# First layer of a two-layer graph attention kernel: the end steps of a row tile at other places in four engines' programs

**Profile.** One profiled execution on the slowest core, in us unless ns is written; L12 is line 12 of the kernel. 1 busy time (PEld: TensorE's weight loads), 2 busy tenths in 40 slices (PEclk: granted clock), 3 DMA queues, 4 the chain that ended last, 5 costly groups with the idle time before them and its releaser, 6 DMA issues. The chain is left out here.

```text
span 5559.4 us, 80739 instructions
## 1 busy us (share of the span) xinstructions
PE 4964.3 (89%) x25172; PEld 2316.8 (42%) x25172; DVE 4574.5 (82%) x4559; ACT 3369.0 (61%) x5056; POOL 2860.2 (51%) x2960
## 2 busy tenths in 40 slices
PE   6798889888888888898888898949999999999998
PEld 4121111111211112121121121218888888888887
DVE  4898899999999989889999899956777777677775
ACT  2676777777767777677676776734444444444443
POOL 0877778778777787787777877830000000000000
PEclk9899999999999999999999999979999999999999
DMA  7654544445444444444444454349888888888883
GB/s 199 116 100 77 95 91 82 89 78 94 89 82 90 89 82 89 90 82 89 82 91 88 82 95 86 65 81 198 167 163 162 159 162 165 160 160 162 164 159 73
DMA packets 616572, 628.75 MB, mean 113 GB/s; under 512 B 27648, under 2 KB 603776, under 8 KB 616064
## 3 DMA queue, kind: packets, MB, share of 16 engines
q1 hardware_dynamic: 616064, 622.60, 59.3%
HBM read 605.55 MB, written 16.92 MB: 112 GB/s over the span
## 5 line engine op out<-in xcount | busy, mean ns | idle before, releaser
L1014 PE MATMUL l_acc<-l_W,V 128*64 128x512 f32 x8192 | 2057.4, 624 | 446.6 <-DVE l_W L782 360.6
L934 ACT ACTIVATE l_W<-l_ab,fac_t 128x512 f32<-128x512 f32 x2048 | 1358.1, 712 | 973.7 <-PE l_den L1016 946.8
L780 DVE SCALAR_TENSOR_TENSOR l_W<-l_W,l_gT 128x1536 f32<-128x1536 f32 x1024 | 1781.4, 1740 | 50.9 <-issue 24.4
L1304 PE MATMUL l_acc<-l_x,l_w 128*128 128x257 f32 x8192 | 1781.6, 380 | 44.1 <-DMA l_x<-x_dram 35.0
L1304 PEld LDWEIGHTS l_acc<-l_x,l_w 128*128 128x128 f32 x8192 | 1557.6, 190 | 268.2 <-issue 35.5
L1270 ACT ACTIVATE l_w<-l_at,neg_bound,sq 128x512 f32<-128x512 f32 x1024 | 777.8, 807 | 993.5 <-PE l_acc L1304 977.3
L1014 PEld LDWEIGHTS l_acc<-l_W,V 128*64 128x64 f32 x8192 | 507.9, 139 | 1916.7 <-DVE l_W L782 977.2
L867 POOL TENSOR_TENSOR adj_ring<-adj_ring,l_shown 128x1024 f32<-128x1024 f32 x512 | 1221.1, 2385 | 79.5 <-issue 8.5
L1016 PE MATMUL l_den<-l_W,fac_z 128*32 128x512 f32 x8192 | 1120.1, 617 | 0.8 <-issue 0.6
L859 POOL TENSOR_SCALAR l_W<-l_ab,fac_t 128x512 f32<-128x512 f32 x1024 | 717.1, 704 | 579.8 <-PE l_den L1016 526.1
L1208 DVE SCALAR_TENSOR_TENSOR l_w<-l_at,l_w 128x1024 f32<-128x1024 f32 x512 | 623.7, 1218 | 456.3 <-ACT l_w L1270 456.3
(11 more groups left out here) (116 smaller groups left out, 1134.3 us busy)
## 6 DMA issues: line engine op xcount, KB each, us to landing
adj_ring<-in_adj_dram SPq DMA_DIRECT2D x1024, 512.0 KB, 8.9
f_first<-in_adj_dram SPq DMA_DIRECT2D x32, 512.0 KB, 7.2
l_ab<-a_dram SPq DMA_DIRECT2D x48, 256.0 KB, 4.2
f_x_in<-in_x_dram SPq DMA_DIRECT2D x64, 128.0 KB, 4.2
E<-in_x_dram SPq DMA_DIRECT2D x64, 128.0 KB, 10.0
x_dram<-l_y SPq DMA_DIRECT2D x64, 128.0 KB, 2.1
l_x<-x_dram SPq DMA_DIRECT2D x16, 512.0 KB, 16.2
l_xn<-x_dram SPq DMA_DIRECT2D x16, 512.0 KB, 11.4
```

The source lines that it names most:

```text
L780: dve.scalar_tensor_tensor(out=w, in0=w, scalar=1.0, in1=g.unsqueeze(1).to_broadcast([P, HD, SUP]), op0=ALU.max, op1=ALU.mult)
L934: last = act.activation(W[:, c % RING, h, :], ab[:, h, :], ACT.Copy, scale=F.t[:, c, h:h + 1])
L1014: pe.matmul(acc[h // 2][half, :], V[:, c, h, :], W[:, c % RING, h, :], start=(c == 0), stop=(c == T - 1))
L1304: mm = pe.matmul(acc[b][it][:, 0:D + 1], w[:, g % RING, h * SUP + it * P:h * SUP + (it + 1) * P], X1[:, c, :], start=(c == 0), stop=(c == ...
```

**Starting point.**

| what | before |
|---|---|
| median of 3 runs | 5551.06 us |
| profiled execution, time / span | 5561.14 us / 5559.4 us |
| granted TensorE clock, mean of the core | 0.963 |
| PE busy | 4964.3 us (89%) |
| DVE busy | 4574.5 us (82%) |
| ACT busy | 3369.0 us (61%) |
| POOL busy | 2860.2 us (51%) |

**Reference program.**

```python
# x: 8192 x 256, adj: 8192 x 8192, f32; layer 0: 4 heads of 64; layer 1: one score per column
Wh = (h @ W).reshape(n, H, D)
e = jax.nn.leaky_relu(e_i[:, None, :] + e_j[None, :, :], NEG_SLOPE) + adj_bias[:, :, None]
e = jnp.where(mask, -jnp.inf, e)                       # mask: adj_bias == 0
alpha = jax.nn.softmax(e, axis=1)
out = elu(jnp.einsum('ijh,jhd->ihd', alpha, Wh).reshape(n, H * D))
x = _layernorm(x + out)                                # end of layer 0
...
scores = jnp.squeeze(inputs @ H_v, -1)                 # layer 1 starts from these
```

**Patch.** Six steps in the programs stand at other places; no operation, buffer or semaphore is added or taken away, and the distance of 11 steps between row tiles stays. Residual stands two steps earlier, stats, rstd and norm two later, score four later, and the store one later. In numbers of c for the first row tile, before: stats 17, residual 19, rstd 23, score 24, norm 25, store 28; after: residual 17, stats 19, rstd 25, norm 27, score 28, store 29. Normalise (7), elu_parts (13) and elu_exp (15) stay.

```diff
@@ SyncE
-                    if when(c, 28) is not None and not first:
-                        store_x1(s - 1, when(c, 28))
+                    if when(c, 29) is not None and not first:
+                        store_x1(s - 1, when(c, 29))
@@ VectorE
-                        for start, step in ((7, normalise), (17, stats), (24, score)):
+                        for start, step in ((7, normalise), (19, stats), (28, score)):
@@ GpSimd
-                        for start, step in ((13, elu_parts), (19, residual), (23, rstd)):
+                        for start, step in ((13, elu_parts), (17, residual), (25, rstd)):
@@ ScalarE
-                        for start, step in ((15, elu_exp), (25, norm)):
+                        for start, step in ((15, elu_exp), (27, norm)):
```

**Effect.** Faster: a run takes 3.7% less time than it did.

The changed kernel takes 5349.26 us (median of 4 runs, 5342.39 to 5350.09) against 5551.65 us for the kernel before: 202.4 us less, a ratio of 0.9632 with a 95% interval of 0.9615 to 0.9648. The profiled execution took 5350.09 us over a span of 5348.1 us.

The account below looks back on a forecast made before the run. The prediction took VectorE to set the first layer's pace, its wait for GpSimd's residual lying on the path. Against 5551.65 us before, 194 + 9 - 28 = 175 us less gave 5376 us, range 5345 to 5430.

Parts of the forecast that it names:

- The wait lies on the path: First layer, VectorE's wait before the statistics: it weighs on only afterwards, so the 194.1 us should go nearly whole.
- The term of 194 us: VectorE's wait before a row tile's statistics for GpSimd's residual, first layer: 194.1 us in 63 waits, gone nearly whole.
- the term of 9 us: VectorE's wait before the score, first layer: most of its 9.3 us should go, with the score four steps later.
- The 28 us taken off: First layer: deduction, given as 20 to 30 us, for GpSimd's exponential wait, VectorE's wait for ScalarE's products, TensorE's pace.
- the sum of 175 us: Whole kernel: predicted gain, 194 + 9 - 28 = 175 us.
- Two to three steps ahead, by program order: First layer: VectorE asks at step 17 for GpSimd's step 19 residual; GpSimd leads two to three steps, about 3.1 us wait per tile.
- The rival: GpSimd waits at the earlier residual, delaying masks; 3 us per tile move to VectorE's turn or weighting: about 5560 us; no separate chance.

**Why the prediction was right.**

**The main cause.** The gain is the wait of VectorE's statistics for GpSimd's residual. In the loop over super-tiles, which holds 60 of the 64 row tiles, it went from 180.5 us to nothing, and the kernel from 5551.65 to 5349.26 us. With the residual alone moved from step 19 to 17, and all else left, the kernel took 5364.17 us against 5562.1 us for the kernel before, run beside it (ratio 0.9645, against 0.9632 for the whole change), and the wait was gone. With everything moved but the residual it took 5369.43 us (0.9649), and the wait was gone as well. In these runs it was enough that the residual doesn't stand behind the statistics in step number; the further distance is a margin, and within the intervals of these three ratios it bought nothing that can be told.

**The wait lies on the path: right.** The prediction took the whole wait as a gain, since VectorE paces the layer and weighs on only afterwards. VectorE's idle time fell by 193.7 us, of which the wait is 180.7, and its busy time by 17.6; the span fell by their sum, 211.3 us. None of the wait came back elsewhere: no other idle time of VectorE grew by more than the 4.0 us before its turn. With the residual alone moved, the 180.5 us of waits went and the kernel took 197.9 us less.

**The term of 194 us: some 13 us too large.** Three of the 63 waits, 13.6 us, stand behind the loop, at the row tiles of the last super-tile. No place in the loop can help them, and the change doesn't touch that code. The same holds for the term of 9 us, the wait of the score for ScalarE's norm: all of it stands behind the loop, and it was 9.3 us after as before. A glance at when the waits happen would have told it.

**The 28 us taken off: wrong, none of the three came.** The prediction feared that GpSimd would stand at the earlier residual for ScalarE's exponential, that VectorE's wait for ScalarE's products would grow, and that TensorE would take over part of the pace. No wait of GpSimd for the exponential shows in the trace after; VectorE's wait for ScalarE's products was 22.9 us against 21.8; TensorE still stood 212.7 us for VectorE's second weighting. TensorE also had more room than was reckoned: the weightings of the first layer run from 171.6 to 3669.6 us of the span before, 3498 us and not some 3,410. Its granted clock, near the upper of its two levels (2.4 GHz) in both kernels, rose from 0.963 to 0.973 in the mean, and its mean matmul of the numerators shrank from 624 to 613 ns. The clock does not make the gain: the changed kernel with the residual moved to one step behind the statistics had 0.973 too, and took 5410.30 us.

**The term that was missing: the score, 23.5 us.** The prediction took operations at new places to cost what they cost at the old ones. The score is a multiply and sum of two tiles in SBUF; it took 1347 ns in the mean before and 979 ns after. The page before gave the clue, in one group whose mean hides two kinds. Two neighbours from the timeline of the kernel before:

```profile
2029.06 2.39 POOL L867 TENSOR_TENSOR adj_ring<-adj_ring,l_shown 128x1024 f32<-128x1024 f32 x1
...
2029.64 2.09 DVE L815 CUSTOM_DVE_ANT_0 l_ex<-l_y,hv 128x256 f32<-128x256 f32 x1
```

The score began 0.58 us into GpSimd's mask and ended 0.28 us after it. One that began 0.18 us ahead of a mask took 0.41 us (at 1992.29). Before, 39 of the 64 scores began under a mask and took 74.9 of the 86.2 us in all; after, 29, and 37.2 of 62.7 us. GpSimd's shorter instructions lengthen it too: after, 17 scores began under the clamp just ahead of the mask (line 865, 1.04 us) and took 14.8 us, up to 1.08 each. The Trainium skill, "SBUF — State Buffer", section "SBUF: two separate sides", has this as an exclusive lock on a port pair that GpSimd shares with VectorE, held for a whole instruction, which a VectorE instruction with two SBUF inputs has to get. The trace agrees: each of the 39 ended 0.28 to 0.29 us after its mask, wherever in the mask it had begun. VectorE's first weighting, with one input in SBUF and one in PSUM, took 1739 to 1740 ns in the mean in every run. The copy of a factor (line 773), 0.43 us without GpSimd's work beside it, also ended 0.28 us after the mask that it began under; 4 of its 16 did so before and 14 after, which is how it gave 13.6 us back, against 9.7 us less waiting ahead of it.

So the sum of 175 us was 27 us short of the measured 202: the loop's wait and the score, 180.5 + 23.5 = 204 us, carry it, and the other differences nearly cancel. That the time came so near is partly luck: the sum held 22 us too much in its two waits, took off 28 us where next to nothing came back, and lacked the score's 23.5 us.

**"Two to three steps ahead, by program order": right for the outcome, too simple for the size.** That the waits were near 3 us (3.01 us in the mean of the 60) has a cause that step numbers don't show. GpSimd's product for a step waits for TensorE to free the ring slot of four steps earlier (1.75 us of waiting ahead of the 3.08 us stall that the rows before show), and from there it needs 5.73 us through its mask to the residual's end; VectorE in that time gets through only what its program holds up to the statistics. What stands there hides about as much of the wait. The runs show it: with the residual put back to two steps behind the statistics in the changed kernel, 62.9 us of waits came back in the loop and not 180.5, and that kernel took 5462.40 us. There an earlier row tile's score stands in those two steps for three of the four row tiles of a super-tile, and these waited 0.10 to 0.71 us; the first, with no score ahead of it, waited 3.04 us. When the score was moved behind the statistics the wait doubled to 124.6 us. In the kernel before, the score alone moved into the last steps ahead of the statistics cut the wait from 180.5 to 140.7 us and the time to 5482.81 us (ratio 0.9872). That the ring bounds GpSimd's lead is read from the timelines; no run here has a deeper ring.

**The rival: fell.** It had the 3 us per row tile only change place, to VectorE's turn or weighting, for 5560 us. The idle time before the turn was 63.1 us after and 59.1 before, that before the first weighting 45.3 and 50.9.

**What to carry to other kernels.**

Where engines run programs in order, list for each hand-over the place where it is made and the place where it is asked for, and how far the maker can get ahead: here the ring it fills held it. Where the waiting engine sets the pace, the total of its waits, less those outside the loop, is a first estimate of the gain from moving one of the two places; it was here, 180.5 of 202 us. Move one number alone first, since here one did nearly all of it. Then look at what the moved operations meet at their new places, and at what fills the steps ahead of the wait.

**What the runs showed of the hardware.**

A VectorE instruction of 0.41 us with two inputs in SBUF can take up to 2.5 us when it begins under a GpSimd mask of 2.38 us: it ended 0.28 to 0.29 us after the mask each time. Its total over 64 of them went from 26.4 us, in the kernel where none began under a mask, to 103.7 us, where 44 did; moving it by a few steps is worth as much as a wait of a microsecond a row tile.

One kernel, in which a score was VectorE's last work before the loop's jump, stood 9.1 to 10.1 us at the loop's head 13 times with no wait that the profile names. No other run had it, and no run here says what it is.
